# Gathering A in two halves of its columns in a fused adapter and expert kernel

## What was changed

Each engine now gathers the first eight of the sixteen columns of A for its sequences, and, once the first of these gathers has landed, the other eight columns. W(0, 1) is issued between the two on SyncE's queue, W(0, 2) and W(0, 3) after them. The repacking of slices 0 and 1 waits for the first halves, that of slices 2 and 3 for the second halves as well. The runtime check of the indices is left out at A's reading (it stays at B's). There are 5 matmuls of zeros instead of 7. W(1, 0) is issued ahead of Eg instead of behind it. Three tables have a semaphore of their own and are issued ahead of the other constants; ScalarE's repacking of slice 3 comes after the issues of all of them.

```diff
-WARM_UP = 7
+WARM_UP = 5
+FIRST_HALF, SECOND_HALF = slice(0, CH // 2), slice(CH // 2, CH)
...
-            _, values = nc.values_load_multi_w_load_instructions(ids_sb[0:1, batches[0]:batches[-1] + 1], engines=[eng.engine],
-                                                                 min_val=0, max_val=A.shape[0] - 1)
-            return zip(batches, values)
+            _, values = nc.values_load_multi_w_load_instructions(
+                ids_sb[0:1, batches[0]:batches[-1] + 1], engines=[eng.engine], min_val=0, max_val=A.shape[0] - 1,
+                skip_runtime_bounds_check_because="every number is read again, with the check, for the gather of B")
+            return list(zip(batches, values))
 
-        def gather_a(eng, b, index, loaded):
+        def gather_a(eng, b, index, columns, loaded):
             p = place(b)
-            eng.dma_start(a_raw[:, p:p + 1, :, :], A[bass.ds(index, 1)].rearrange("a p c r -> p a c r")).then_inc(loaded, 16)
+            eng.dma_start(a_raw[:, p:p + 1, columns, :], A[bass.ds(index, 1), :, columns].rearrange("a p c r -> p a c r")).then_inc(loaded, 16)
+
+        def wait_later(eng):
+            for i, batches in enumerate((SP_GATHERS, ACT_GATHERS, POOL_GATHERS)):
+                eng.wait_ge(a_later[i], 16 * len(batches))
...
 # SyncE
-            for b, index in load_ids(sp, SP_GATHERS):
-                gather_a(sp, b, index, a_first if b == SP_GATHERS[0] else a_loaded)
+            numbers = load_ids(sp, SP_GATHERS)
+            for b, index in numbers:
+                gather_a(sp, b, index, FIRST_HALF, a_first if b == SP_GATHERS[0] else a_loaded)
 
             sp.wait_ge(a_first, 16)
-            for s in range(1, QUARTERS):
+            load_w(0, 1)
+            for b, index in numbers:
+                gather_a(sp, b, index, SECOND_HALF, a_later[0])
+            for s in range(2, QUARTERS):
                 load_w(0, s)
...
+            load_w(1, 0)
             sp.dma_start(eg_sb, EgT).then_inc(eg_loaded, 16)
-            load_w(1, 0)
             load_w(1, 1)
...
 # GpSimd
+            for b, index in numbers:
+                gather_a(pool, b, index, FIRST_HALF, a_pooled)
+
+            pool.wait_ge(a_first, 16)
+            for b, index in numbers:
+                gather_a(pool, b, index, SECOND_HALF, a_later[2])
+
+            pool.wait_ge(tables_loaded, 16 * N_TABLES)
...
 # ScalarE
             act.wait_ge(a_first, 16)
+            for b, index in numbers:
+                gather_a(act, b, index, SECOND_HALF, a_later[1])
             act.wait_ge(a_loaded, 16 * (BATCH - len(POOL_GATHERS) - 1))
             act.wait_ge(a_pooled, 16 * len(POOL_GATHERS))
-            for s in (1, 3):
+            def pack(s):
                 pack_a(s * QC, (s + 1) * QC, lambda o, i: act.activation(o, i, ACT.Copy)).then_inc(a_act, 1)
 
-            act.dma_start(spread_sb, spread).then_inc(consts_loaded, 16)
-            act.dma_start(block8_sb, block8).then_inc(consts_loaded, 16)
+            pack(1)
+
+            act.dma_start(spread_sb, spread).then_inc(tables_loaded, 16)
+            act.dma_start(block8_sb, block8).then_inc(tables_loaded, 16)
+            act.dma_start(desc_raw, rank_desc).then_inc(tables_loaded, 16)
             act.dma_start(ident_sb[:, :], ident).then_inc(ident_loaded, 16)
-            act.dma_start(desc_raw, rank_desc).then_inc(consts_loaded, 16)
             act.dma_start(fold_raw[0:PARTS * QUAD, :, :], fold).then_inc(consts_loaded, 16)
             act.dma_start(fold_raw[PARTS * QUAD:P, :, :], fold[0:QUAD]).then_inc(consts_loaded, 16)
             act.dma_start(bias_sb[:, :], bias).then_inc(consts_loaded, 16)
+            wait_later(act)
+            pack(3)
...
 # VectorE
             pack_a(1, QC, dve.tensor_copy).then_inc(a_dve, 1)
+            wait_later(dve)
             pack_a(2 * QC, 3 * QC, dve.tensor_copy).then_inc(a_dve, 1)
-            dve.wait_ge(consts_loaded, 16 * N_CONSTS)
+            dve.wait_ge(tables_loaded, 16 * N_TABLES)
```

More of the change, by code:

```diff
@@ L178, in adaln_ffn_kernel @@
         a_pooled = sem("a_pooled")
+        a_later = [sem(f"a_later{i}") for i in range(3)]
         be_loaded = sem("be_loaded")
         eg_loaded = sem("eg_loaded")
+        tables_loaded = sem("tables_loaded")
         consts_loaded = sem("consts_loaded")
@@ L220, in adaln_ffn_kernel @@
         out_ready = sem("out_ready")
-        N_CONSTS = 6
+        N_TABLES, N_CONSTS = 3, 3
         block = ctx.enter_context(nc.Block())
         def load_ids(eng, batches):
-            _, values = nc.values_load_multi_w_load_instructions(ids_sb[0:1, batches[0]:batches[-1] + 1], engines=[eng.engine],
-                                                                 min_val=0, max_val=A.shape[0] - 1)
-            return zip(batches, values)
-        def gather_a(eng, b, index, loaded):
+            _, values = nc.values_load_multi_w_load_instructions(
[3 more added lines that the diff above has]
+        def gather_a(eng, b, index, columns, loaded):
             p = place(b)
-            eng.dma_start(a_raw[:, p:p + 1, :, :], A[bass.ds(index, 1)].rearrange("a p c r -> p a c r")).then_inc(loaded, 16)
+            eng.dma_start(a_raw[:, p:p + 1, columns, :], A[bass.ds(index, 1), :, columns].rearrange("a p c r -> p a c r")).then_inc(loaded, 16)
+        def wait_later(eng):
+            for i, batches in enumerate((SP_GATHERS, ACT_GATHERS, POOL_GATHERS)):
+                eng.wait_ge(a_later[i], 16 * len(batches))
         def pack_a(first, end, copy):
@@ L339, in _ @@
             pool.wait_ge(ids_loaded, 16)
-            for b, index in load_ids(pool, POOL_GATHERS):
-                gather_a(pool, b, index, a_pooled)
-            pool.wait_ge(consts_loaded, 16 * N_CONSTS)
+            numbers = load_ids(pool, POOL_GATHERS)
+            for b, index in numbers:
[4 more added lines that the diff above has]
+            pool.wait_ge(tables_loaded, 16 * N_TABLES)
             for k in range(2):
@@ L375, in _ @@
             act.wait_ge(ids_loaded, 16)
-            for b, index in load_ids(act, ACT_GATHERS):
-                gather_a(act, b, index, a_loaded)
+            numbers = load_ids(act, ACT_GATHERS)
+            for b, index in numbers:
+                gather_a(act, b, index, FIRST_HALF, a_loaded)
             act.wait_ge(warm_ready, 1)
@@ L575, in _ @@
             dve.wait_ge(tables_ready, 2)
+            dve.wait_ge(consts_loaded, 16 * N_CONSTS)
             split_g(1)
@@ L709, in _ @@
             pe.wait_ge(hd_ready, 1)
+            pe.wait_ge(consts_loaded, 16 * N_CONSTS)
             multiply_m(0, 0)
```

## What the kernel has to compute

```python
def cond(x, A, B, adapter_ids):                  # A: 64 x 2048 x 16, B: 64 x 16 x 2048
    Bx = jnp.einsum('bni,bri->bnr', x, B[adapter_ids])
    return jnp.einsum('bnr,bor->bno', Bx, A[adapter_ids])

def ffn(x, W_base, b_base, W_gate, A, B):        # W_base: 2048 x 2048, 8 experts of rank 16
    result = jnp.einsum('bnd,od->bno', x, W_base) + b_base
    probs = softmax(jnp.einsum('bnd,ed->bne', x, W_gate))
    top_p, top_i = jax.lax.top_k(probs, 2)
    top_p = top_p / jnp.sum(top_p, axis=-1, keepdims=True)
    route_w = jnp.sum(one_hot(top_i, 8) * top_p[..., None], axis=-2)
    h = jnp.einsum('bnd,erd->bner', x, A)
    return result + jnp.einsum('bner,eor->bno', h * route_w[..., None], B)

out = x + ffn(cond(x, L0_cond_A, L0_cond_B, itok_B_4_50), ...)
```

## The kernel as it stood

| | before |
|---|---|
| time, median of 3 runs (lowest to highest) | 242.29 us (241.66 to 243.15) |
| time of the profiled execution | 242.01 us |
| its span in the profile | 240.4 us |
| TensorE matmul (PE) busy | 234.5 us, 98% of the span |
| VectorE (DVE) busy | 126.8 us, 53% |
| ScalarE (ACT) busy | 35.1 us, 15% |
| GpSimd (POOL) busy | 22.2 us, 9% |
| DMA moved | 88.57 MB, mean 368 GB/s |
| chain of work that ended last | PE 93%, DMA 4%, DVE 1% |

### Its profile

One profiled execution on the slowest core, in us unless ns is written; L12 is line 12 of the kernel. 1 busy time (PEld: TensorE's weight loads), 2 busy tenths in 40 slices (PEclk: granted clock), 3 DMA queues, 4 the chain that ended last, 5 costly groups with the idle time before them and its releaser, 6 DMA issues.

```text
span 240.4 us, 2954 instructions
## 1 busy us (share of the span) xinstructions
PE 234.5 (98%) x1139; PEld 100.9 (42%) x1139; DVE 126.8 (53%) x260; ACT 35.1 (15%) x68; POOL 22.2 (9%) x48
## 2 busy tenths in 40 slices
PE   7999999999999999999999999999999999999993
PEld 3443663433543443444343534343344354354441
DVE  0100060200646373394783990986198489569984
ACT  0300001313200400102300103400430000010000
POOL 2000020010011000100020020012001201101000
PEclk9999999999999999999999999999999999999999
DMA  5999999999999999999999999988989985824996
GB/s 202 380 417 421 412 422 416 425 414 421 420 419 424 424 417 420 425 413 307 349 368 427 423 427 426 412 367 282 358 321 357 330 367 241 359 102 184 397 380 262
DMA packets 15680, 88.57 MB, mean 368 GB/s; under 512 B 2162, under 2 KB 4594, under 8 KB 5682
## 3 DMA queue, kind: packets, MB, share of 16 engines
q1 hardware_dynamic: 10082, 58.00, 60.8%
q0 software_dynamic: 4128, 29.62, 30.0%
q10 hardware_dynamic: 1456, 0.75, 1.0%
HBM read 54.82 MB, written 33.55 MB: 368 GB/s over the span
## 4 chain that ended last, share of the span: by engine, by line
PE 93%; DMA 4%; DVE 1%; DVEq 0%; issue 0%
PE out_ps L683 31%; PE g_ps L623 19%; PE g_ps L683 16%; PE bx_ps L652 12%; DMA m_sb<-WT 4%; PE out_ps L609 3%; PE out_ps L638 3%; PE tok_ps L660 3%; PE out_ps L633 2%; PE tok_ps L698 2%; PE bx_ps L666 1%; PE g_ps L638 0%; DVE x_sb L572 0%; PE g_ps L633 0%; DVE z_sb L471 0%; PE tok_ps L706 0%
## 5 line engine op out<-in xcount | busy, mean ns | idle before, releaser
L683 PE MATMUL out_ps<-zt_sb,m_sb 128*128 128x512 f32 x168 | 77.7, 597 | 0.0
L572 DVE SCALAR_TENSOR_TENSOR x_sb<-out_ps,bias_sb,x_sb 128x512 f32<-128x512 f32 x74 | 53.5, 748 | 15.0 <-PE out_ps L683 11.0
L623 PE MATMUL g_ps<-m_sb,a_sb 128*128 128x512 f32 x128 | 57.6, 597 | 0.2
L683 PEld LDWEIGHTS out_ps<-zt_sb,m_sb 128*128 128x128 f32 x168 | 31.0, 190 | 39.1 <-issue 35.5
L683 PE MATMUL g_ps<-zt_sb,m_sb 128*128 128x512 f32 x86 | 41.9, 599 | 0.0
L623 PEld LDWEIGHTS g_ps<-m_sb,a_sb 128*128 128x128 f32 x128 | 23.4, 190 | 29.3 <-issue 26.9
L572 DVE SCALAR_TENSOR_TENSOR x_sb<-g_ps,bias_sb,x_sb 128x512 f32<-128x512 f32 x37 | 27.3, 748 | 13.7 <-PE g_ps L683 12.0
L652 PE MATMUL bx_ps<-x_sb,b_sb 128*32 128x512 f32 x224 | 26.0, 595 | 0.0
L683 PEld LDWEIGHTS g_ps<-zt_sb,m_sb 128*128 128x128 f32 x86 | 15.7, 190 | 19.3 <-issue 17.6
L368 POOL DMA_DIRECT2D out<-x_sb x24 | 12.8, 532 | 102.1 <-DVE x_sb L572 102.1
L411 ACT ACTIVATE m_sb<-out_ps 128x512 f32<-128x512 f32 x28 | 14.5, 603 | 20.0 <-PE out_ps L638 20.0
(11 more groups left out here) (79 smaller groups left out, 102.8 us busy)
## 6 DMA issues: line engine op xcount, KB each, us to landing
x_sb<-xT SPq DMA_DIRECT2D x28, 1024.0 KB, 13.6
out<-x_sb POOLq DMA_DIRECT2D x24, 1024.0 KB, 9.1
m_sb<-WT SPq DMA_DIRECT2D x16, 1024.0 KB, 12.5
out<-x_sb SPq DMA_DIRECT2D x7, 512.0 KB, 2.9
m_sb<-xT SPq DMA_DIRECT2D x3, 1024.0 KB, 15.6
out<-m_sb POOLq DMA_DIRECT2D x3, 1024.0 KB, 8.9
m_sb<-EgT SPq DMA_DIRECT2D x1, 1088.0 KB, 13.5
be_sb<-BeT SPq DMA_DIRECT2D x1, 1024.0 KB, 11.7
```

The costliest lines, as they stand in the source:

```text
L572: dve.scalar_tensor_tensor(out=x, in0=out_bank[OUT_BANK[n]][:, :], scalar=bias_sb[:, c:c + 1], in1=x, op0=ALU.add, op1=ALU.add).then_inc(o ...
L623: mm = pe.matmul(g_ps[q % 2][:, :], a_sb[:, c, :, :].rearrange("p b r -> p (b r)"), w_ring[:, s, i, :], start=(c == 0), stop=(c == CH - 1))
L683: pe.matmul(out_bank[OUT_BANK[n]][:, :], m_sb[:, b // STRIPS, c // QC, b % STRIPS, (c % QC) * P:(c % QC + 1) * P], zt_sb[:, b % Z_SLOTS, : ...
```

## On the chip

Run time stayed within half a per cent, up by 0.3%.

The changed kernel takes 243.41 us (median of 20 runs, 242.75 to 244.05) against 242.75 us for the kernel before (median of 20 runs, 241.62 to 243.59). The ratio is 1.003, with a 95% interval of 1.0017 to 1.0043: slower by 0.3%, or about 0.7 us. The profiled execution took 243.56 us, with a span of 241.9 us; that of the kernel before took 242.01 us with a span of 240.4 us and lies near the low end of those 20 runs, so the two traces differ by 1.5 us, about twice as much as the medians.

What follows compares the result with a forecast made beforehand. TensorE was taken to bound the kernel, so only a sooner start could save time: 242.3 minus 1.0 to 1.3 us (1.3 us sooner, 0.3 us perhaps lost again) gave 241.1 us, range 240.2 to 242.2.

Steps and rivals of the forecast that it cites:

- The start: First product of W, held up by A: expected at about 8.4 us instead of 9.74 us, 1.3 us sooner.
- half of A is less to wait for: Gathers before the first product: 0.52 MB instead of 1 MB at about 380 GB/s, about 1.4 us less to wait for.
- The missing check: Issue of A's gathers: without the check of the indices it may come some 0.3 us sooner.
- A loss of 0.3 us: Second slice of W, bound by DMA: there only about 1.0 us sooner, so 0.3 us of the 1.3 us is lost.
- The step that failed: Later slices of W: 3.4 us each, against 2.5 us that a megabyte takes at 420 GB/s.
- full from 12 us on only: DMA at the second slice of W: moves little more than 400 GB/s and is full from 12 us on.
- The way to the other side: Start: halves land no sooner, TensorE idle from 8.0 us, first slices slow; about 245 us; slower by over 1% given 0.05.
- W(1, 0) ahead of Eg: Load of W(1, 0), which took 10.64 us from its issue and released TensorE: gets 1.09 MB of Eg out of its way.

## Looking back

### Why the prediction was wrong

The main cause: gathering A in halves leaves DMA partly idle from 6 to 13 us (287 GB/s instead of 386, 0.69 MB or 1.65 us of its time), and DMA is full at about 420 GB/s from then to 108 us, so this time is not made up before TensorE needs slices of W that have no slack. (W(q, s) below is the 1 MB slice s of quarter q of W.) TensorE starts 1.11 us sooner and then waits for W for 2.5 us; when it has multiplied W(2, 1) it is 1.51 us behind, and it stays so to the end. That is the pair of traces; the medians are 0.7 us apart. With A gathered whole, and all else of the change kept, the kernel took 241.59 us, 0.4% below the kernel before; with the halves alone put into the kernel before, 243.51 us, 0.5% above it; and with A gathered whole but W(0, 1) to W(0, 3) held back, so that DMA stood idle on purpose (246 GB/s over the same stretch), 243.72 us.

Point by point:

- The start was forecast about 1.3 us sooner, at 8.4 us. It came 1.11 us sooner, at 8.63 us. The mechanism was right, half of A is less to wait for, but the size was not: 1.4 us was forecast for it, and with the halves alone put into the kernel before the repacking began 0.63 us sooner (8.74 against 9.37 us), from gathers issued at 4.16 us instead of 3.96. The other 0.5 us of the 1.11 came with the rest of the change.
- The missing check was to bring A some 0.3 us sooner. The issues did come 0.8 us sooner (3.15 against 3.96 us), but by themselves they bring nothing: with whole gathers issued at 3.16 us A could be repacked at 9.45 us, as before (9.37 us). DMA was at 337 to 434 GB/s from 3 to 6 us in the kernel before, so there was little to move sooner.
- A loss of 0.3 us was forecast at the second slice, W(0, 1), which was to be there only 1.0 us sooner. Nothing was lost there. The rows are weight loads (the instructions that bring a block of A into TensorE) at W(0, 1), first of the kernel before, then of the changed kernel:

```profile
13.46 0.30 PEld L623 LDWEIGHTS g_ps<-m_sb,a_sb 128*128 128x128 f32 x2 [0.88 <-DMA m_sb<-WT]
14.00 0.19 PEld L623 LDWEIGHTS g_ps<-m_sb,a_sb 128*128 128x128 f32 x1 [0.24 <-issue]
```

```profile
11.92 0.41 PEld L650 LDWEIGHTS g_ps<-m_sb,a_sb 128*128 128x128 f32 x2 [0.45 <-DMA m_sb<-WT]
12.57 0.19 PEld L650 LDWEIGHTS g_ps<-m_sb,a_sb 128*128 128x128 f32 x1 [0.24 <-issue]
```

- In the changed kernel the first load of the slice came 0.2 us late and the third, at 12.57 us, was back in step (1.28 us, or three times 0.43 us, behind the last load of the first slice at 11.29 us). It was the kernel before that lost about 0.3 us here, so the lead grew from 1.11 to 1.43 us (12.57 against 14.00 us). This term had the wrong sign; it is not what made the kernel slower.
- **The step that failed** is the claim that behind the second slice nothing more is lost, because the later slices have 3.4 us each, against 2.5 us that a megabyte takes at 420 GB/s. It gives slack to each slice as if W had DMA to itself. The same queue also carries Eg, the experts' matrix, B and x between the slices, and DMA was full over the whole stretch. What the runs show in its place: TensorE waited 0.90 us at W(0, 2), 0.42 us at W(2, 0) and 1.20 us at W(2, 1), and W(2, 1) landed once 18.3 MB had gone through DMA, at 49.03 us. In the kernel before, a row that the prediction did not read shows TensorE at the edge of W(2, 1) (timeline):

```profile
47.24 0.19 PEld L623 LDWEIGHTS g_ps<-m_sb,a_sb 128*128 128x128 f32 x1 [0.24 <-DMA m_sb<-WT]
```

- This weight load has the usual gap of 0.24 us, but the gap was ended by the load of W(2, 1): it landed just in time. So what DMA loses ahead of it is paid there (1.5 us for the 1.65 us lost), and TensorE's lead is worth nothing. With Eg put back ahead of W(1, 0), TensorE waited 0.96 us at W(1, 0) and yet began W(2, 1) at the same 49.08 us, and the kernel took 243.44 us against 243.41 us.
- The DMA throughput was also read as full from 12 us on only. In fact it was at 374 and 376 GB/s from 6 to 8 us, with the 16 DMA engines busy throughout (shares of 1.05 and 1.06), and the gathers of A themselves kept it so while W(0, 1) was on its way. The halves took this filling away: 85 GB/s from 7 to 8 us. With W(0, 1) issued without the wait for A, that microsecond moved 337 GB/s and the kernel took 242.45 us, 1.0 us less in the median (0.4 us less in the traces).
- The way to the other side that was named was that the halves land no sooner, TensorE stands idle and its first slices run at the slow pace of the first zeros, 0.86 us an instruction. It did not happen: the halves did land sooner, and after 1.00 us of idle time the first product's weight loads came 0.43 us apart. (The granted clock is 1.00 in both stretches and does not tell the two paces apart.) The slower time came by a way that the prediction had not named.
- W(1, 0) ahead of Eg did what was forecast: it was no longer waited for. It did not change the time (243.44 us with the old order, 243.41 us with the new), since W(2, 1) is set by all the bytes ahead of it and not by their order.

What stays open: why 10 to 13 us runs at 291 GB/s with the second halves. Against the size of the packets speaks that the first halves, of the same size, moved 367 GB/s from 6 to 7 us, against 374 for whole rows before. For it speaks that from 11 to 12 us the 16 engines were busy throughout (share 1.07) with packets nearly all under 2 KB (473 of 495) and moved 302 GB/s. Splitting by partitions instead of columns slowed the first parts as well (207 GB/s) and settled nothing. Filling the hole from 7 to 8 us alone brings the time back to that of the kernel before, not below it.

### What to carry to other kernels

Where DMA is full for a long stretch, as here, its idle time ahead of that stretch is a cost in itself, and an engine that starts sooner gains nothing if the first transfer without slack is set by all the bytes before it. Look for that transfer: a row whose idle time was ended by a DMA although the gap is of the usual length shows one that arrives just in time. Before a transfer is split so that its first part lands sooner, see what will fill the queue when that part is done, and issue it ahead of time.

### What the runs showed of the hardware

- After an empty queue DMA took 2 us to come back to its full rate. With whole gathers and W(0, 1) held back until they had landed, W(0, 1) was issued at 9.44 us into an idle DMA. Nothing moved before 10.4 us; the half microseconds from 10 us on had 131, 66 and 115 GB/s, and 428 GB/s came only from 11.5 us. The Trainium skill (DMA: Bandwidth & Descriptors, "Latency and other measured facts") gives about 0.6 us to the first byte for such a queue; in this trace it was 0.96 us from the start of the issue.
- Small packets got few bytes through beside large ones. From 9 to 11 us of the changed kernel (its queues: packets, MB, share of 16 engines) ScalarE's queue, q10, with the second halves, moved about as many packets as SyncE's, q1, with W, but a fourteenth of the bytes:

```profile
q1 hardware_dynamic: 97, 0.69, 87.4%
q10 hardware_dynamic: 99, 0.05, 8.4%
```

- The second halves, issued from 6.6 us on, could be repacked only at 13.90 us. Not all of that is the small packets: SyncE's three stood behind W(0, 1) in its own queue, and GpSimd's queue moved no packet from 8 to 11 us, which the trace does not explain. By the Trainium skill (DMA: Bandwidth & Descriptors, "Queues, rings and completion order") each DMA engine goes round between its queues packet by packet; the equal counts of q1 and q10 agree with that.
